# A hybrid image kernel: fp32 products issued as four matmuls of 32 stationary columns

**Profiler page.** How to read it: one execution, slowest core, us unless ns; L and a number is a source line. 1 busy time by engine, 2 the same in 40 slices (tenths; PEclk the granted TensorE clock), 3 DMA queues, 4 the chain that set the end, 5 groups by cost and what they waited for, 6 DMA issues and landing times. The chain is left out here.

```text
span 2630.3 us, 63424 instructions; the slowest of 8 cores (2622.1 to 2630.3 us)
## 1 busy us (share of the span) xinstructions
PE 2305.9 (88%) x26908; PEld 1185.9 (45%) x26911; DVE 1797.3 (68%) x3754; ACT 1235.8 (47%) x1726; POOL 316.0 (12%) x335
## 2 busy tenths in 40 slices
PE   1898789999989887999999897789999977689799
PEld 0554334444445442444444554334444434234698
DVE  6356878888824687888886256878888833654753
ACT  0144346666652442666667245336666650112122
POOL 1142100000003410000000142100000000025000
PEclk9556889999985587999999556989999988689899
DMA  2000000000000000000000000000000011100232
GB/s 78 1 1 1 13 15 13 15 12 11 7 1 1 1 8 14 13 14 13 11 12 2 1 1 1 13 12 16 15 12 11 7 42 51 22 1 0 60 90 65
DMA packets 51196, 44.69 MB, mean 17 GB/s; under 512 B 19703, under 2 KB 45562, under 8 KB 50362
## 3 DMA queue, kind: packets, MB, share of 16 engines
q1 hardware_dynamic: 48898, 39.01, 5.7%
q10 hardware_dynamic: 2016, 1.64, 0.2%
HBM read 26.06 MB, written 0.29 MB: 10 GB/s over the span
## 5 line engine op out<-in xcount | busy, mean ns | idle before, releaser
L672 ACT ACTIVATE step_room<-ps,factors 128x768 f32<-128x768 f32 (+2 forms) x876 | 769.0, 882 | 485.3 <-PE ps L966 475.7
L1474 DVE TENSOR_REDUCE max_parts<-ps 128x1 f32<-128x512 f32 (+3 forms) x1488 | 849.2, 606 | 168.4 <-PE ps L925 135.5
L983 PE MATMUL ps<-step_room,V 128*32 128x384 f32 (+4 forms) x3504 | 703.8, 480 | 26.1 <-ACT step_room L672 16.7
L987 PE MATMUL ps<-step_room,ones 128*32 128x384 f32 (+4 forms) x3504 | 715.7, 481 | 0.0
L925 PE MATMUL ps<-K,kv_big 96*32 96x512 f16 (+2 forms) x5760 | 557.4, 369 | 50.1 <-DVE max_parts L1474 23.0
L966 PE MATMUL ps<-kv_big,K 98*32 98x384 f16 (+2 forms) x6936 | 453.4, 323 | 11.1 <-DMA kv_big<-shift 11.1
L925 PEld LDWEIGHTS ps<-K,kv_big 96*32 96x32 f16 x5760 | 157.2, 94 | 393.5 <-DVE max_parts L1474 300.4
L966 PEld LDWEIGHTS ps<-kv_big,K 98*32 98x32 f16 x6936 | 202.1, 97 | 213.2 <-issue 101.0
L983 PEld LDWEIGHTS ps<-step_room,V 128*32 128x32 f32 (+3 forms) x3504 | 184.5, 110 | 149.6 <-ACT step_room L672 84.9
L1463 DVE TENSOR_SCALAR step_room<-places,place 72x128 f16<-72x128 f16 (+12 forms) x624 | 201.8, 379 | 25.4 <-PE ps L901 23.1
L576 POOL TENSOR_TENSOR O<-O,sums 128x384 f32<-128x384 f32 (+2 forms) x54 | 48.6, 901 | 1319.3 <-DVE sums L1505 1319.3
(11 more groups left out here) (283 smaller groups left out, 2564.5 us busy)
## 6 DMA issues: line engine op xcount, KB each, us to landing
kv_big<-q_high SPq DMA_DIRECT2D x288, 24.0 KB, 1.8
filt<-in_phi SPq DMA_DIRECT2D x64, 108.0 KB, 2.6
m_in<-in_m_plus SPq DMA_DIRECT2D x16, 256.0 KB, 3.0
m_in<-in_m_minus SPq DMA_DIRECT2D x16, 256.0 KB, 3.2
kv_big<-q_low SPq DMA_DIRECT2D x144, 24.0 KB, 1.8
x<-in_x SPq DMA_DIRECT2D x2, 1152.0 KB, 9.7
up_w<-in_up SPq DMA_DIRECT2D x1, 2304.0 KB
kv_big<-q_high SPq DMA_DIRECT2D x96, 18.0 KB, 1.8
```

Of the source, the lines that this page charges most:

```text
L672: act.activation(probs[0:rows, slot, :, 0:s.QC], ps[0:rows, 2 * slot:2 * slot + 2, 0:s.QC], ACT.Exp, scale=factors[0:rows, 2:3]).then_inc( ...
L983: pe.matmul(ps[DH * j:DH * (j + 1), 4 + pair, 0:s.QC], V[s.index][0:rows, b, kt, hd * DH:(hd + 1) * DH], probs[0:rows, slot, j, 0:s.QC], s ...
L987: mm = pe.matmul(ps[64 + DH * j:64 + DH * (j + 1), 4 + pair, 0:s.QC], ones[0:rows, 0:DH], probs[0:rows, slot, j, 0:s.QC], start=kt == 0, s ...
L1474: free(dve.tensor_reduce(max_parts[0:s.P, place_, hd * s.QT + qt, k:k + 1], bank()[0:s.P, 0:size], AX, ALU.max))
```

**Timings so far.**

| | before |
|---|---|
| median of 3 runs | 2637.26 us (2634.45 to 2637.31) |
| the profiled execution | 2632.14 us |
| its span, slowest core (others) | 2630.3 us (2622.1 to 2630.3) |
| granted TensorE clock, mean of the slowest core | 0.862 |
| PE busy, instructions | 2305.9 us (88%), 26908 |
| PEld busy, instructions | 1185.9 us (45%), 26911 |
| DVE, ACT, POOL busy | 1797.3 us (68%), 1235.8 us (47%), 316.0 us (12%) |
| TensorE waits for DVE on line 925 | 23.0 us in 91 waits |

**Computes.**

```python
def psa(f, qw, qb, kw, kb, vw, vb, ow, ob):
    B, N, C = f.shape
    d = C // NUM_HEADS                      # 4 heads of 32
    k = int(N * SPARSE_RATIO)               # 0.6 of the keys are kept
    Q = (f @ qw + qb).reshape(B, N, NUM_HEADS, d).transpose(0, 2, 1, 3)
    K = (f @ kw + kb).reshape(B, N, NUM_HEADS, d).transpose(0, 2, 1, 3)
    V = (f @ vw + vb).reshape(B, N, NUM_HEADS, d).transpose(0, 2, 1, 3)
    scores = jnp.einsum('bhnd,bhmd->bhnm', Q, K) / jnp.sqrt(jnp.float32(d))
    _, idx = jax.lax.top_k(scores.mean(axis=2), k)
    sV = jnp.take_along_axis(V, idx[..., None], axis=2)
    ss = jnp.take_along_axis(scores, idx[:, :, None, :], axis=3)
    aw = jax.nn.softmax(ss, axis=-1)
    o = jnp.einsum('bhnk,bhkd->bhnd', aw, sV)
    return o.transpose(0, 2, 1, 3).reshape(B, N, C) @ ow + ob
...
# merge: enlarge the three scales, 1x1 convolution cf_w, batch norm, added to x
# second block, on 2304 tokens of 128 channels:
t = t + _L1_attn_ref(_ln_t(t), Wq, Wk, Wv)          # causal, one head of 128
t = t + _L1_ffn_ref(_ln_t(t), sigma, phi, M_u, M_phi_plus, M_phi_minus, log_weights, gumbel)
# ffn: 16 long causal convolutions, each followed by a 128 x 128 mixing matrix
```

**Change tried.** A helper, by_columns, issues one product as up to four matmuls of 32 stationary columns (the last one smaller where the columns are 72), each writing its own 32 partitions of the same bank; all four read the same moving operand. All products with fp32 operands outside the sparse attention go through it: the scale convolutions, the mean scores, the projections and output projections, the merging, and in the second block the norms, projections, scores, values, sums and mixing. bf16 products that belong to the same accumulation (the bias rows, the causal masks) and the bf16 scores for the row maxima go through it too. The counts and ranks of the search, the one-hot gathers, the transposes and the fp16 convolutions stay as they were. The order of the products and all waits are unchanged. Of the diff the hunks of the merging and of the rest of the second block are left out; they have the same form.

```diff
@@ -760,6 +760,14 @@
             def await_feed():
                 pe.wait_ge(fed, feeds.step())
 
+            def by_columns(o, weights, moving, start=True, stop=True):
+
+                columns = weights.shape[1]
+                for a in range(0, columns, 32):
+                    e = min(a + 32, columns)
+                    mm = pe.matmul(o[a:e], weights[:, a:e], moving, start=start, stop=stop)
+                return mm
+
             pe.wait_ge(group_mean_in, 16)
 
             for j in range(2):
...
@@ -782,21 +790,21 @@
                 next(rest)
                 next(rest)
                 await_feed()
-                full(pe.matmul(bank()[:, 0:6], psa_w[:, li, 0, :], totals[:, 0:6], start=True, stop=True))
+                full(by_columns(bank()[:, 0:6], psa_w[:, li, 0, :], totals[:, 0:6]))
                 w = bank()
                 for j in range(3):
-                    mm = pe.matmul(w[:, j:j + 1], abs_w[:, j, :], totals[:, 6:7], start=True, stop=True)
+                    mm = by_columns(w[:, j:j + 1], abs_w[:, j, :], totals[:, 6:7])
                 full(mm)
-                full(pe.matmul(bank()[:, 0:1], psa_w[:, li, 1, :], psa_b[:, li, 2:3], start=True, stop=True))
+                full(by_columns(bank()[:, 0:1], psa_w[:, li, 1, :], psa_b[:, li, 2:3]))
                 next(rest)
                 await_feed()
                 qm = q_mean[:].rearrange("p g h -> p (g h)")
-                full(pe.matmul(bank()[:, 0:NG], key_w_t[:, li, :], qm, start=True, stop=True))
-                full(pe.matmul(bank()[:, 0:NG], key_b_wide[:], qm, start=True, stop=True))
+                full(by_columns(bank()[:, 0:NG], key_w_t[:, li, :], qm))
+                full(by_columns(bank()[:, 0:NG], key_b_wide[:], qm))
                 full(pe.transpose(bank()[0:2, 0:128], bounds[:, 6:8], ident[:]))
                 next(rest)
                 await_feed()
-                full(pe.matmul(bank()[:, 0:2], ones[0:2, :], bounds[0:2, 2:4], start=True, stop=True))
+                full(by_columns(bank()[:, 0:2], ones[0:2, :], bounds[0:2, 2:4]))
                 w = bank()[:, 0:NG * NTMAX].rearrange("p (g t) -> p g t", g=NG)
                 for s in SCALES:
                     for b in range(B):
@@ -814,18 +822,18 @@
                         pe.wait_ge(high_ready, n + 1 - RING)
                     for j in range(2):
                         o = ps[0:s.P, n % RING, 256 * j:256 * j + 256]
-                        pe.matmul(o, f[s.index][:, b, (t + j) * s.P:(t + j + 1) * s.P],
-                                  kv_w[:, li, :], start=True, stop=False)
-                        mm = pe.matmul(o.rearrange("p (h e) -> p h e", h=HEADS)[:, :, 0:DH], ones_bf[0:3, 0:s.P],
-                                       key_b_parts[:, li * 128:(li + 1) * 128].rearrange("p (h e) -> p h e", h=HEADS),
-                                       start=False, stop=True)
+                        by_columns(o, f[s.index][:, b, (t + j) * s.P:(t + j + 1) * s.P], kv_w[:, li, :],
+                                   start=True, stop=False)
+                        mm = by_columns(o.rearrange("p (h e) -> p h e", h=HEADS)[:, :, 0:DH], ones_bf[0:3, 0:s.P],
+                                        key_b_parts[:, li * 128:(li + 1) * 128].rearrange("p (h e) -> p h e", h=HEADS),
+                                        start=False, stop=True)
                     mm.then_inc(proj_full, 1)
                     n += 1
                     yield
                 for s, b, c in Q_ITEMS:
                     pe.wait_ge(high_ready, n + 1 - RING)
-                    pe.matmul(ps[:, n % RING, 0:s.QC], psa_w[:, li, 0, :], f[s.index][:, b, c * s.QC:(c + 1) * s.QC],
-                              start=True, stop=True).then_inc(proj_full, 1)
+                    by_columns(ps[:, n % RING, 0:s.QC], psa_w[:, li, 0, :],
+                               f[s.index][:, b, c * s.QC:(c + 1) * s.QC]).then_inc(proj_full, 1)
                     n += 1
                     yield
@@ -939,8 +947,7 @@
             def project_output(li, n):
                 s = PARTS[n][0]
                 pe.wait_ge(divided, li * len(PARTS) + n + 1)
-                full(pe.matmul(bank()[:, 0:s.QC], psa_w[:, li, 1, :], O[:, output_room(n), 0:s.QC],
-                               start=True, stop=True))
+                full(by_columns(bank()[:, 0:s.QC], psa_w[:, li, 1, :], O[:, output_room(n), 0:s.QC]))
 
             def attend(li):
                 base = li * len(STEPS)
...
@@ -1129,12 +1134,12 @@
                         pe.wait_ge(probs1_ready, base + n - 1)
                     for j, (kt, q0) in enumerate(steps[n]):
                         o = ps[:, 2 * slot + j, q0:CHUNK1]
-                        pe.matmul(o, k1[:, kt * 128:(kt + 1) * 128], q1[:, c * CHUNK1 + q0:(c + 1) * CHUNK1],
-                                  start=True, stop=False)
-                        mm = pe.matmul(o, ones_bf[0:2, :], q_aug[0:2, c, q0:CHUNK1], start=False, stop=kt < 3 * c)
+                        by_columns(o, k1[:, kt * 128:(kt + 1) * 128], q1[:, c * CHUNK1 + q0:(c + 1) * CHUNK1],
+                                   start=True, stop=False)
+                        mm = by_columns(o, ones_bf[0:2, :], q_aug[0:2, c, q0:CHUNK1], start=False, stop=kt < 3 * c)
                         if kt >= 3 * c:
-                            mm = pe.matmul(ps[:, 2 * slot + j, q0:q0 + 128], ident_bf[:], causal_kq[:],
-                                           start=False, stop=True)
+                            mm = by_columns(ps[:, 2 * slot + j, q0:q0 + 128], ident_bf[:], causal_kq[:],
+                                            start=False, stop=True)
                     mm.then_inc(scores1, 1)
 
                 scores(0)
@@ -1151,7 +1156,7 @@
                     for j, (kt, q0) in enumerate(steps[n]):
                         flags = dict(start=kt == 0, stop=kt == 3 * c + 2)
                         p = probs1[:, slot, j, q0:]
-                        mm = pe.matmul(ps[:, 4 + c % 2, q0:CHUNK1], V1[:, kt, :], p, **flags)
+                        mm = by_columns(ps[:, 4 + c % 2, q0:CHUNK1], V1[:, kt, :], p, **flags)
                     mm.then_inc(probs1_used, 1)
                     if n + 2 < len(steps):
                         scores(n + 2)
...
@@ -1184,8 +1189,8 @@
                 pe.wait_ge(mix_ready, k + 1)
                 for a, e, i in PIECES:
                     for o in range(2):
-                        mm = pe.matmul(own_outputs(a, e), m_mix[:, k % 2, o, i, :], conv_out[:, k % 2, :, o, a:e],
-                                       start=False, stop=k == FILTERS - 1 and e in (OWN2, OWN) and o == 1)
+                        mm = by_columns(own_outputs(a, e), m_mix[:, k % 2, o, i, :], conv_out[:, k % 2, :, o, a:e],
+                                        start=False, stop=k == FILTERS - 1 and e in (OWN2, OWN) and o == 1)
                 mm.then_inc(mixed, 1)
 
             for k in range(FILTERS):
```

More of the change, by code:

```diff
@@ L774, in _ @@
                     for c in range(s.NC):
-                        full(pe.matmul(bank()[:, 0:s.QC], scale_w[:, s.index, :],
-                                       resized[s.index][:, b, c * s.QC:(c + 1) * s.QC], start=True, stop=True))
+                        full(by_columns(bank()[:, 0:s.QC], scale_w[:, s.index, :],
+                                        resized[s.index][:, b, c * s.QC:(c + 1) * s.QC]))
             def mean_scores(li, rest):
@@ L1032, in _ @@
                         for j in range(min(3, s.NT - k0)):
-                            mm = pe.matmul(w[0:s.P, j * 128:(j + 1) * 128],
-                                           f[k][:, b, (k0 + j) * s.P:(k0 + j + 1) * s.P], cf_w[:, k, :],
-                                           start=True, stop=True)
+                            mm = by_columns(w[0:s.P, j * 128:(j + 1) * 128],
+                                            f[k][:, b, (k0 + j) * s.P:(k0 + j + 1) * s.P], cf_w[:, k, :])
                         full(mm)
@@ L1041, in _ @@
                     w = bank()[:, 0:BIG.QC]
-                    pe.matmul(w, cf_w[:, 2, :], f[2][:, b, j * BIG.QC:(j + 1) * BIG.QC], start=True, stop=False)
+                    by_columns(w, cf_w[:, 2, :], f[2][:, b, j * BIG.QC:(j + 1) * BIG.QC], start=True, stop=False)
                     terms = [(k, n, t) for k in range(2) for n, (jj, t) in enumerate(UP[k]) if jj == j]
                     for k, n, t in terms:
-                        mm = pe.matmul(w, G[k][:, b, t, :], up_w[k][:, n * BIG.QC:(n + 1) * BIG.QC],
-                                       start=False, stop=(k, n, t) == terms[-1])
+                        mm = by_columns(w, G[k][:, b, t, :], up_w[k][:, n * BIG.QC:(n + 1) * BIG.QC],
+                                        start=False, stop=(k, n, t) == terms[-1])
                     full(mm)
@@ L1051, in _ @@
                 await_feed()
-                full(pe.matmul(bank()[:, 0:CHUNK1], mean_all[:], x_own[:, t], start=True, stop=True))
```

(24 more changed lines are left out.)

**Forecast.** TensorE was taken to set the pace in projections and selection; 48 us there plus some 24 us elsewhere make 72 us, a clock allowance brings 80 us. Forecast 2,557 us, range 2,490 to 2,615.

**Effect.** Change in run time: -1.2%.

The changed kernel takes 0.9882 of the time of the kernel before (95% interval 0.9858 to 0.9905): about 2,606 us against 2,636.8, a gain of 31 us. (The plain median of its four runs, 2,649.73 us, lies higher because in two of them one die ran at a lower clock; the ratio leaves those out.) 80 us were forecast.

What follows compares the result with a forecast made beforehand.

Steps and rivals of the forecast that it cites:

- Four pieces of 32 columns run beside each other and hide their loads: From the attention's existing 32-column fp32 pieces: starts 10 ns apart, next pass after 0.33 us, two cycles a column for 384 columns.
- The other 0.41 us is waiting for weights, which the split hides: Half a key/value item, 1.37 us: 853 ns for two passes and 107 ns for the bias product; the rest is weight loading.
- 16 us a layer from the projections: Projections and selection: 52 halves give 21 us, 18 query products 4 us, less 9 us; 48 us in all.
- 9 us off for the counts and for VectorE: Deduction from each layer's projection gain: counts stay 128 wide and interleaved, and the search's VectorE steps limit some rounds.
- 24 us from the output projections, the merging and the second block's attention, as they have the same gaps, 0.1 us a product: 54 output projections, merging and second attention: same gaps at full clock, about 0.1 us a product, some 24 us together.
- The products with four moving columns are a wash: 156 products at 217 ns a pass, all loading; a quarter of the columns four times gains nothing.
- the way to a slower kernel: 1,248 narrow passes at 110 ns take 137 us against 68; with mixing and width-change drains, 2,690 us; slower chance 0.12.
- 8 us from a clock that rises sooner: Small allowance for an earlier clock rise from fewer TensorE gaps, bringing 72 us to 80 us; not counted on.

**Why the direction was right and the gain less than half of the forecast.**

The main cause of the 31 us gained, where 80 were forecast: of the 0.41 us in which TensorE stood still at each half of a key/value item (an fp32 product of two passes and its bf16 bias product), the split removes only 0.10 to 0.14 us, because most of it is made by the bias product, which contracts over 3 array rows between products that contract over 128. Giving that product 128 rows (zeros in the rest) and changing nothing else in the kernel before brought 52 us, more than the change itself: about 30 us by shorter steps and the rest with a higher clock (estimate from the median steps). On top of the change it closed the half item from 1.24 to 0.96 us and took the kernel to 0.970 of the time before.

1. "Four pieces of 32 columns run beside each other and hide their loads": right. In the changed kernel the four pieces of a pass start 7 ns apart at half the clock, and the second pass starts 427 ns after the first, its streaming time at 1.2 GHz; before it was 566 ns.

2. "The other 0.41 us is waiting for weights, which the split hides": this step failed. The median steps in the changed kernel are 584 ns from the second pass to the bias product (427 streamed) and 221 ns from there to the next product (107 streamed): 0.27 us of gap a half, not shorter than before (566 and 213 ns). With the bias product over 128 rows these gaps are gone inside an item in both widths. The four measured half items of 128 tokens at half the clock show it in one table:

| bias product | 128 columns at once | four times 32 columns |
|---|---|---|
| over 3 rows | 1.34 us | 1.24 us |
| over 128 rows | 1.07 us | 0.96 us |

The loads are worth 0.10 to 0.11 us, the rows 0.27 to 0.28 us. The Trainium skill, TensorEngine Tiling (Array Packing), Tiling Modes, says that a change of the tiling mode drains TensorE, while a change of the tile within a mode does not. The trace agrees: with 3 rows between 128-row products there is a gap of some 0.11 to 0.16 us on each side, and with the zeros the gap is gone. With the zeros a gap of 0.14 to 0.16 us stands instead behind the last bias product of an item, ahead of the count's 2-row product. That 3 rows are another mode than 128 is read from these gaps.

3. "16 us a layer from the projections": this step failed with the one before it, and 3.7 us a layer were measured: with the projections back at full width the three stages of first projections, key products and search took 11.2 us more over the three layers (3.8, 3.5 and 3.9 us). By the steps: 52 halves at 0.11 us (139 ns gained, 18 and 8 lost) are 5.9 us, where the forecast had 21, and 18 query products at 0.14 us are 2.5 us, where it had 4. Against that stand the changes of column shape between the projection items and the counts, which stay 128 wide: 31 entries into an item at 78 ns more (105 against 27), 17 exits from a key/value item at 144 ns more (224 against 80) and 13 from a query item at 20 ns more (640 against 620), 5.1 us a layer. The sum is 3.3 us, near the 3.7 measured. The prediction had taken 9 us off for the counts and for VectorE. The shape changes were a real cost of that kind. VectorE was not: TensorE's waits for it in the count rose from 14.9 to 15.7 us in the whole kernel. The stage of the search got 2.0 us shorter in a layer, of 102 us.

4. "24 us from the output projections, the merging and the second block's attention, as they have the same gaps, 0.1 us a product": this step failed too, and that the total looks right is luck. With only the key, value and query projections back at full width the kernel still took 0.993 of the time before, 19 us less. But by stages the three that were named gave 2.7, nothing and 2.4 us, 5 of the 24. The others were not in the sum: 5.3 us in the small products of the mean scores and 4.6 in the convolutions with their mixing. Most of the named products had no gap to lose. In the kernel before, the passes of the merging followed each other after 322 ns and those of probabilities times V in the second block after 323, where 384 columns stream for 320 (medians at full clock). In the key products of the second block the step between the passes fell from 427 to 347 ns, but the steps to and from their 2-row bf16 product grew from 418 and 261 to 436 and 271.

5. "The products with four moving columns are a wash": the premise was wrong. These 156 products (key tokens times the mean query) were taken to be split, but the change leaves them at full width. Their term in the sum was zero, so it does no harm; but the way to a slower kernel that was built on them (137 us where they took 68) could not happen. The other part of that way, a cost at each change of width, did come: it is the 5.1 us a layer above.

6. "8 us from a clock that rises sooner": hardly. The granted clock over the projections, key products and search is 0.554 of full speed after and 0.542 before (median of the cores; 0.868 and 0.863 over the whole kernel). It did rise once the gaps were closed: with the bias product over 128 rows and the split it is 0.702 over these stages, and they take 367 us where they took 438 before. Closing the gaps by the 128 rows on top of the change brought 54 us by stages. Of these the steps at half the clock account for about 33, as an estimate, and the other 21 came with the clock, after 17 us more of waiting for VectorE in the count. The runs do not separate what raised the clock: the shorter standstills or the larger number of array rows that the bias product uses.

**What to carry to other kernels.**

Before putting a gap on TensorE down to weight loads, take the step from start to start on both sides of each product and subtract the streaming time: a gap beside a product with few contraction rows can be a change of the array's shape, as it was here. Padding that product with zero rows to the shape of its neighbours was free between them; where the product behind it has few rows as well, the gap moves there. Splitting wide products into 32 columns pays best where the neighbours have that shape too; where 128-column products are interleaved, count the entries and exits first (here they took 5.1 of 8.4 us a layer). Take such steps in each kind of product before giving them all the same gain. And take the largest gap in a loop and name its cause by one small edit, before rewriting every product around it.

**What the runs showed of the hardware that was not expected.**

- A bf16 product over 3 rows between fp32 products over 128 rows costs 0.27 us of standstill at 1.2 GHz; over 128 rows, and followed by another 128-row product, it costs its streaming time of 0.11 us and no more.
- The gap between two passes of one fp32 product with 128 columns depends on what came ahead: in the second block before the change, at full clock, the second pass follows 427 ns after a first that came behind a 2-row product, and 323 ns after one that came behind 128-row products (384 columns, 320 ns of streaming; medians of the 8 cores).
- TensorE was busy for 63.3 of 65 us in a stretch of the search of the kernel before and still had the granted clock 0.50. In the run with split products and 128 rows it was busy for 53.4 us of the same stretch, and the clock was 0.71. The stretch is the same in time, not in work. The windows, columns in the first line:

```profile
core 6: us, PE busy (x) PEld busy (x) DVE busy (x) ACT busy (x) POOL busy (x), PEclk, DMA share, GB/s
132.00:197.00 65.00, 63.27 (x455) 33.36 (x455) 39.34 (x95) 28.05 (x48) 27.61 (x23) 0.50 0.01 1
```

and with the split and the bias product over 128 rows:

```profile
132.00:197.00 65.00, 53.40 (x861) 27.71 (x858) 46.81 (x117) 35.69 (x60) 31.41 (x30) 0.71 0.01 2
```

Over the whole stage of the search, which is the same work in each kernel (medians of the cores), TensorE was busy for 93% of it at a clock of 0.55 before, for 93% at 0.57 after the change, and for 84% at 0.73 with the split and the 128 rows. Which of the two, the share or the clock, followed from the other is not shown.
